# The loads of the stacked destination rows move from SyncE's queue to ScalarE's, behind the last message of a half tile

## The diff under test

The load of each half's buffer is taken out of SyncE's program and put into ScalarE's, directly behind the Relu of the last visit of that half. ScalarE loads both halves of tile 0 at the start of each pass and then, within tile i, the halves of tile i + 1. So that the loop has one form, tile 49 loads a tile 50, which is never read; `stack_dram` gets one more tile for it, which is set to zero at the start. The counts that TensorE waits for are adapted. SyncE keeps the slot lists and the store, and no longer waits for `f_gat` in a pass. VectorE waits at the end of a layer for the last slot lists.

```diff
-        stack_dram = nc.dram_tensor("rows_stacked", [NT, PARTS, GW, RG, D], ...).ap()
+        stack_dram = nc.dram_tensor("rows_stacked", [NT + 1, PARTS, GW, RG, D], ...).ap()
...
-                def stack(half, at, free):
-                    sp.wait_ge(f_gat, free)
-                    sp.dma_start(cur[:, half].rearrange("q g d -> q (g d)"), stack_dram[at].rearrange("o p i g d -> (o p i) (g d)")
-                                 ).then_inc(f_cur[half], 16)
-
                 for half in range(2):
                     lists(0, half, slice(1, 2), visit_base(kk, 3))
-                sp.wait_ge(f_gat, visit_base(kk, 2))
                 with sp.Fori(0, NT // 2) as i:
                     for w in range(2):
                         for half in range(2):
                             end = part_end(kk, half)
-                            stack(half, bass.ds(i * 2 + w, 1), i * (2 * n) + visit_done(w - 1, kk, end, 2))
                             lists(1 - w, half, bass.ds(i * 2 + (w + 2), 1), i * (2 * n) + visit_done(w - 1, kk, end, 3))
...
-                stack(0, slice(NT - 1, NT), visit_done(NT - 1, kk, 2, 2))
...
-                        pe.wait_ge(f_cur[half], i * 16 + (kk * (NT + 1 - half) + tile + 1) * 16)
+                        pe.wait_ge(f_cur[half], i * 16 + (kk * (NT + 1) + tile + 1) * 16)
...
+                def stack(half, at):
+                    act.dma_start(cur[:, half].rearrange("q g d -> q (g d)"), stack_dram[at].rearrange("o p i g d -> (o p i) (g d)")
+                                  ).then_inc(f_cur[half], 16)
+
                 act.wait_ge(f_sca, visit_base(kk))
+                act.wait_ge(f_gat, visit_base(kk, 2))
+                act.wait_ge(f_stack, 64 * NB_LOOPS * (l + 1))
+                for half in range(2):
+                    if kk:
+                        act.wait_ge(f_cur[half], 16 * kk * (NT + 1))
+                    stack(half, slice(0, 1))
                 with act.Fori(0, NT) as i:
                     for pos in range(VISIT[h]):
                         act.wait_ge(f_gat, visit_done(i, kk, pos, 2))
                         act.wait_ge(f_sca, before_visit(i, kk, pos))
                         act.activation(msgs[:, SLOT[pos], :, 0:D], psCell[SLOT[pos]]..., ACT.Relu).then_inc(f_msg, 1)
+                        if pos in (2, VISIT[h] - 1):
+                            stack(part_of(pos), bass.ds(i + 1, 1))
+                for half in range(2):
+                    act.wait_ge(f_cur[half], 16 * (kk + 1) * (NT + 1))
...
+            dve.wait_ge(f_list[0][1], 64 * (l + 1) * (NT // 2 + 1))
             dve.wait_ge(f_add[1], 1 + 2 * (l + 1) * (NT + 1))
...
+            sp.dma_start(stack_dram[NT].rearrange("p i g d -> (p i) g d"), zrow[0:96, 0:D // 2].bitcast(BF16)...
+                         .to_broadcast([96, RG, D])).then_inc(f_pad, 16)
             sort_sp(sp)
-            sp.wait_ge(f_pad, 16 * PARTS)
+            sp.wait_ge(f_pad, 16 * PARTS + 16)
```

More of the change, by code:

```diff
@@ L142, in build @@
         regroup_dram = nc.dram_tensor("slots_regrouped", [128, 2, RG, NT * KS], BF16, kind="Internal").ap()
-        stack_dram = nc.dram_tensor("rows_stacked", [NT, PARTS, GW, RG, D], BF16, kind="Internal").ap()
+        stack_dram = nc.dram_tensor("rows_stacked", [NT + 1, PARTS, GW, RG, D], BF16, kind="Internal").ap()
         Hf = sb("Hf", [128, (NT + 1) * D])
@@ L1708, in _ @@
             for p in range(PARTS):
-                sp.dma_start(stack_dram[:, p, P % GW:GW, RG - 1, :], zrow[0:NT, 0:D // 2].bitcast(BF16).rearrange("t (o d) -> t o d", o=1)
+                sp.dma_start(stack_dram[0:NT, p, P % GW:GW, RG - 1, :], zrow[0:NT, 0:D // 2].bitcast(BF16).rearrange("t (o d) -> t o d", o=1)
                              .to_broadcast([NT, GW - P % GW, D])).then_inc(f_pad, 16)
+            sp.dma_start(stack_dram[NT].rearrange("p i g d -> (p i) g d"), zrow[0:96, 0:D // 2].bitcast(BF16).rearrange("t (o d) -> t o d", o=1)
+                         .to_broadcast([96, RG, D])).then_inc(f_pad, 16)
             sort_sp(sp)
-            sp.wait_ge(f_pad, 16 * PARTS)
+            sp.wait_ge(f_pad, 16 * PARTS + 16)
             miss = load_flag(sp)
```

## What the kernel has to compute

```python
h = x @ W_enc.T + b_enc
for l in range(2):
    m = concatenate([h[row], h[col]], axis=-1)
    m = relu(m @ msg_W1[l].T + msg_b1[l])
    m = m @ msg_W2[l].T + msg_b2[l]
    agg = segment_sum(m, col, num_segments=N)
    h = layer_norm(h + concatenate([h, agg], -1) @ upd_W[l].T + upd_b[l])
out = h @ W_out.T + b_out
```

## The kernel as it stood

| | |
|---|---|
| median of 3 executions | 4446.21 us (4445.67 to 4452.02) |
| profiled execution, its own time | 4451.36 us |
| its span | 4449.6 us |
| TensorE matmul busy | 3724.8 us (84%) |
| VectorE busy | 3147.2 us (71%) |
| ScalarE busy | 1946.8 us (44%) |
| gather matmuls L968 and L972 busy | 1408.5 and 1265.9 us |
| Relu L1006, 1300 of them | 778.6 us, 599 ns each |
| chain that ended last, by engine | PE 65%, DVE 14%, issue 10%, DMA 7% |

### Profiler output for the unedited kernel

How to read it: one execution, slowest core, us unless ns; L and a number is a source line. 1 busy time by engine, 2 the same in 40 slices (tenths; PEclk the granted TensorE clock), 3 DMA queues, 4 the chain that set the end, 5 groups by cost and what they waited for, 6 DMA issues and landing times.

```text
span 4449.6 us, 283020 instructions
## 1 busy us (share of the span) xinstructions
PE 3724.8 (84%) x110515; PEld 3237.6 (73%) x110515; DVE 3147.2 (71%) x10135; ACT 1946.8 (44%) x3725; POOL 719.9 (16%) x1709
## 2 busy tenths in 40 slices
PE   2777777589989999559998999955999998998997
PEld 1555555278878888428887888844888888997997
DVE  6999997666656666866665666588888875556555
ACT  0222222434434444334443444434666665555554
POOL 1111112100001111110000111112333321112121
PEclk9778787599999999759999999977999999999999
DMA  3000000277767667027776766622444437995894
GB/s 57 6 5 5 6 6 16 48 200 213 220 194 201 201 203 199 1 68 209 213 214 193 198 199 200 186 38 84 148 148 149 148 122 216 273 274 148 274 274 123
DMA packets 483680, 654.03 MB, mean 147 GB/s; under 512 B 147732, under 2 KB 324093, under 8 KB 483610
## 3 DMA queue, kind: packets, MB, share of 16 engines
q1 hardware_dynamic: 448741, 622.54, 47.7%
q0 software_dynamic: 9600, 19.68, 2.6%
q10 hardware_dynamic: 25269, 10.99, 1.0%
HBM read 537.51 MB, written 115.47 MB: 147 GB/s over the span
## 4 chain that ended last, share of the span: by engine, by line
PE 65%; DVE 14%; issue 10%; DMA 7%; DVEq 1%; ACT 1%; SPq 1%; ACTq 0%; POOLq 0%; POOL 0%
PE psum L968 21%; PE psum L1170 13%; PE psum L1157 9%; PE psum L972 7%; PE psum L986 6%; DMA arena<-rows_stacked 3%; PE psum L1137 3%; DMA rows_stacked<-tabf 3%; PE psum L1374 3%; DVE arena L746 1%; DVE AGGf L739 1%; DVE Hf L1483 1%; PE psum L1145 1%; DVE AGGf L744 1%; PE psum L1362 1%
## 5 line engine op out<-in xcount | busy, mean ns | idle before, releaser
L968 PE MATMUL psum<-tabf,arena 125*32 125x128 bf16 x60384 | 1408.5, 220 | 185.8 <-DMA arena<-rows_stacked 104.5
L968 PEld LDWEIGHTS psum<-tabf,arena 125*32 125x32 bf16 x60384 | 1218.2, 97 | 330.2 <-issue 254.0
L972 PE MATMUL psum<-arena 96*32 96x128 bf16 x20928 | 1265.9, 222 | 19.6 <-issue 16.9
L1006 ACT ACTIVATE arena<-psum 128x512 f32<-128x512 f32 x1300 | 778.6, 599 | 1055.1 <-PE psum L972 1055.1
L1022 DVE TENSOR_SCALAR arena<-tabf,row 125x512 bf16<-125x512 bf16 x1312 | 465.8, 355 | 651.2 <-PE psum L972 595.5
L972 PEld LDWEIGHTS psum<-arena 96*32 96x32 bf16 x20928 | 701.6, 96 | 23.1 <-issue 23.1
L1170 PE MATMUL psum<-tabr,cellr 125*125 125x256 f32 x5000 | 617.3, 283 | 34.6 <-DVE tabr L1613 34.3
L1170 PEld LDWEIGHTS psum<-tabr,cellr 125*125 125x125 f32 x5000 | 600.5, 187 | 35.4 <-issue 34.7
L986 PE MATMUL psum<-arena 128*32 128x129 f32 x10400 | 557.7, 278 | 3.5 <-issue 3.5
L1157 PE MATMUL psum<-tabf,arena 125*125 125x384 bf16 x2500 | 512.2, 327 | 0.0
L1088 ACT CAST cellr<-arena 125x630 fp32r<-125x630 bf16 x500 | 360.0, 720 | 256.8 <-PE psum L1170 186.1
(11 more groups left out here) (203 smaller groups left out, 4799.4 us busy)
## 6 DMA issues: line engine op xcount, KB each, us to landing
arena<-cells_kept SPq DMA_DIRECT2D x500, 315.0 KB
tabf<-slots_turned SPq DMA_DIRECT2D x408, 384.0 KB, 5.0
tabf<-slots_turned SPq DMA_DIRECT2D x306, 288.0 KB, 4.9
cells_kept<-arena SPq DMA_DIRECT2D x625, 126.0 KB
tabf<-slots_turned SPq DMA_DIRECT2D x102, 512.0 KB, 4.8
arena<-rows_stacked SPq DMA_DIRECT2D x404, 96.0 KB, 2.4
table_a<-tabf SPq DMA_DIRECT2D x50, 187.5 KB
rows_of_h<-Hf ACTq DMA_DIRECT2D x15, 560.0 KB
```

Of the source, the lines that this page charges most:

```text
L968: pe.matmul(psCell[b][q:q + GW, g * D:(g + 1) * D], fr, rows, start=g == 0 and p == 0, stop=False, tile_position=(0, q), skip_group_check= ...
L972: m = pe.matmul(psCell[b][q:q + GW, g * D:(g + 1) * D], toB[:, b, g * CELL + q:g * CELL + q + GW], cur[:, part_of(at), g, :], start=g == 0 ...
L1006: act.activation(msgs[:, SLOT[pos], :, 0:D], psCell[SLOT[pos]].rearrange("p (c d) -> p c d", d=D), ACT.Relu).then_inc(f_msg, 1)
```

## On the chip

The edit cost 1.1% of the run time.

The changed kernel takes 4500.37 us (median of 8; 4478.91 to 4507.05), the kernel before 4447.52 us (median of 10; 4445.39 to 4452.02). The ratio is 1.0114, with a 95% interval of 1.01 to 1.0128: about 1.1% slower. The profiled execution (4489.14 us) is a short one of the changed kernel, so the traces show about 38 of the 53 us.

A forecast was written before the change was run, and what follows sets the result against it. TensorE was taken to bound the four passes, with its waits for stack loads to be won: 4446 - 27 = 4419 us, starts and turns put at zero. The range was 4385 to 4456 us.

The forecast's parts named there:

- In its own queue the load need not follow the store: Stack loads on ScalarE share the DMA engines with the store but need not follow it; landing near 2.5 us in all passes.
- the gain of 27 us: In the h = 0 passes, 27 us of the 38.7 us of TensorE's waits for stack loads were taken as saved.
- The lists can only come earlier: SyncE's slot lists no longer wait behind the stack load, which can only bring them earlier; no cost in us given.
- Nothing is to be had in the h = 1 passes: In the two h = 1 passes no wait of TensorE for a stack load was seen, so no gain there.
- The time to be won: TensorE's waits for stack loads within the h = 0 passes, 23.1 and 15.6 us, 38.7 us together.
- The turn: Between passes, the change may lose some 2 us each; put at zero.
- The price of the later issue: ScalarE must finish the 0.60 us Relu first, so the load leaves at 1009.42 us with 3.1 us left.
- The strongest way to the other side: In h = 0, earlier lists delay stack loads to 3.6 us: plus 100 us, about 4507 us; slower overall had 0.21.

## Looking back

### Why the prediction was wrong

The forecast was 4419 us, faster; the kernel takes 4500 us, 1.1% slower. The main cause that the runs show is the order in which SyncE and ScalarE hand their transfers to the DMA engines. In the kernel before, the wait ahead of each stack load also held back the slot lists that stood behind it in SyncE's program. The change took that wait away with the load (below, a stack load: the load of stacked destination rows for one half of a tile). With ScalarE still issuing the loads, but SyncE's lists held until the Relu behind which the load stands had ended, the ratio to the kernel before was 1.0011 (1.0002 to 1.0021) instead of 1.0114, and the two passes with h = 1 went from 491.0 and 497.1 us back to 478.5 and 485.0 us (481.6 and 484.5 us in the kernel before). These two passes hold 22 of the 44 us by which the traces lengthen in the four passes. The other 22 us, in the passes with h = 0, did not come back in that run, and their cause stays open.

**"In its own queue the load need not follow the store" was wrong.** This step carried the gain of 27 us. The load can still finish behind what another engine issued before it. With only half 0 moved to ScalarE, its load landed 4.77 us after its issue in the first h = 1 pass, 0.2 us after slot lists that SyncE had issued 3.2 us earlier; with both halves moved, where no lists had left for 4.5 us, the same load lands in 1.9 us. The packets show how: one load of half 1 in the changed kernel, issued at 1439.66 us, moved its first packet 2.4 us later and its last near 1443.7 us, in the middle of list packets that ran without a break from 1437.5 to 1444.7 us; a load that had no list packets beside its own (issued at 1444.36 us) moved its first after 1.0 us. The Trainium skill says as much in the page "DMA: Bandwidth & Descriptors", section "Issuing engines are not separate DMA queues": transfers started by different engines run on the same 16 DMA engines and interleave, and a second issuer saves only sequencer time. By that, the trace agrees: SyncE no longer spent 0.33 us per stack load, and the landing was not freed.

**"The lists can only come earlier" was the step that cost the h = 1 passes.** It was taken as harmless that SyncE's wait fell away. In h = 1 the lists of the next half went out 0.36 us (median) before the stack load of half 1, in 46 of 46 loads read in the first of them. That load then landed after 4.5 us instead of 1.8, and its use came some 4.7 us after its issue, less in the tail. The cost is 0.4 to 0.5 us per two tiles, 9.4 and 12.6 us in the two passes.

**"Nothing is to be had in the h = 1 passes" was read from the absence of waits.** In these passes the lists alone, and no store, share SyncE's queue with the stack loads. That there was no wait for a stack load showed room, not that the room was safe. Half of the loss the traces show came from there.

**The time to be won was read too large.** The forecast took 38.7 us of waits as lying within the h = 0 passes. Of these 5.7 and 6.6 us are the waits at the turn to the next pass, which the forecast had put aside as a term of its own. Inside the two whole passes there were 17.4 and 11.0 us, 28.4 us in all, so the 27 us were nearly all of it. None was won: the waits there rose to 21.3 and 20.5 us, and those at the turns to 8.5 us each. The turn was foreseen to lose some 2 us and put at zero; from the last Relu of an h = 0 pass to the first of the next it lost 1.7 and 1.5 us.

**In h = 0 the wait moved, and was not removed.** Before, the store left 2.2 us ahead of the next load of half 0, and the Relu of the next tile's first visit came about 0.8 us late. With the wait gone, SyncE issues the store 3.3 us earlier in the loop, now 1.8 us ahead of the load of half 1; that load lands 4.7 us after its issue, and the Relu of visit 3 of the odd tile comes 2.2 us after that of visit 2 instead of 1.3 us. With the stores taken out of the loop the h = 0 passes of the changed kernel shortened by 19.8 and 19.9 us, those of the kernel before by 18.7 and 14.3 us. By these two pairs the moved store accounts for about 1 and 6 us of the 7.0 and 14.8 us that the h = 0 passes lost; 5.9 and 9.2 us are left.

**The price of the later issue was put too high.** The forecast let the load leave when the Relu ends, 0.60 us after its start. The load of half 0 left 0.15 us after the start, 0.08 us later than SyncE did; that of half 1 left 0.08 us after it, 0.08 us later in the first pass and 0.17 us later in the third. Even so the changed kernel stays 6 to 9 us longer in each h = 0 pass without the store in the loop. With the lists and the store held until that Relu had ended, which is nearly the order of the kernel before, these passes took 402.2 and 400.3 us, against 395.3 and 389.6 us of a kernel in the same job whose stack loads all stood in SyncE's program (4460.75 us). Lists and store in front are no longer a reason there. That it is the later issue of load, lists and store is argued, not shown. Elsewhere part of it is paid back: in that same pair the first Relu of the first layer came 5.3 us earlier.

**The strongest way to the other side was named, and its size came out by luck.** It said that lists issued earlier would lie on the DMA engines when the stack load goes out, at 4507 us. That mechanism was measured, but in the h = 1 passes, where it cost 22 us with a landing of 4.5 us. The forecast placed all of it in the h = 0 passes; there the lists still left 0.5 to 0.7 us behind the stack load, as before, and the 100 us it charged for them did not arise. The mechanism should have had the larger chance: the time at which the lists become ready, against that of the stack load, could be read from the trace of the kernel before.

What stays open: the cause of the 22 us in the h = 0 passes, beyond the part of the store. And the traces do not hold the whole difference: the profiled execution of the changed kernel is 11 us below its median and that of the kernel before 4 us above its own, so 15 of the 53 us were not seen in any stretch. Between the changed kernel and the run with the lists held, the traces differ by 26 us, 25 of them in h = 1, while the ratios differ by about 46 us.

### What to carry to other kernels

A wait in an issuing engine's program orders everything behind it, not only the transfer that it stands for. When a transfer moves to another engine, list what that wait also held back, and compare by the trace when each of those becomes ready with when the moved one does. Here a small load that was needed soon had to be issued ahead of large ones that had time, although they stood in another queue; if such a load moves, the others have to be tied to it. And where waits are summed to price a change, the window must end before the turn between two stages, or the turn's wait is counted as theirs.

### What was not expected of the hardware

- Moving half of the stack loads was far worse than moving all or none: with one half moved the kernel took 4633.87 or 4603.23 us, 4.1% and 3.2% over the kernel before. SyncE then sent 1568 KB of lists in one burst of 2.0 us of issue time, ahead of the moved load, which landed 4.7 us after its issue.
- ScalarE's DMA issue did not wait for the end of the Relu in front of it: it came 0.15 us after the start of a Relu of 0.60 us. The load may overwrite its buffer all the same, since the Relu waits for the gather that read it last.
